# The in-projection and convolution of the next 256 tokens, issued between the steps of the scan of the current ones

### What does this kernel compute?

```python
def _mamba2(x, W_in, conv_w, conv_b, dt_bias, A_log, Dskip, norm_w, W_out):
    zxbcdt = x @ W_in.T
    z = zxbcdt[..., :D_INNER]
    xBC = zxbcdt[..., D_INNER:D_INNER + CONV_DIM]
    dt = jax.nn.softplus(zxbcdt[..., D_INNER + CONV_DIM:] + dt_bias)
    ...
    xBC = jax.nn.silu(jnp.transpose(xBC + conv_b[None, :, None], (0, 2, 1)))
    ...
    def step(state, inp):
        dA_t, dt_t, B_t, C_t, x_t = inp
        dBx = jnp.einsum('bh,bn,bhp->bhpn', dt_t, B_t, x_t)
        state = state * dA_t[:, :, None, None] + dBx
        return (state, jnp.einsum('bhpn,bn->bhp', state, C_t))
    ...
    y = _rmsnorm(y * jax.nn.silu(z), norm_w)
    return y @ W_out.T
```

### What does the change do?

The feed of the next group becomes a list of 56 quanta: 1 for the normalised input, 35 for the products, 1 for dt, 18 for the convolutions, 1 for the halo copies. In each `j4` iteration of the scan `pop_q` emits two quanta ahead of the Y matmuls and two at the iteration's end; what is left after the second chunk is emitted there. The feed of the first group of each direction stays ahead of the loop. The soft barrier goes. The PSUM banks `IPB` and `GB` serve the feed, so the CP broadcast has one bank (`CPB`) and its emission moves behind the reads of the CP before it. `zsil` and one tile of `cvo` are doubled. `ynorm` and `dtraw` go: the normalised output is written over `yg2`, and a chunk's VectorE work waits for the stores of the chunk before.

```diff
-        zsil = [B.alloc(f"zsil_{i}", [128, 256], BF16) for i in range(NINNER_CH)]
+        zsilp = [[B.alloc(f"zsil_{j}_{i}", [128, 256], BF16) for i in range(NINNER_CH)]
+                 for j in range(2)]
         cvo = [B.alloc(f"cvo_{i}", [128, 256], BF16) for i in range(NCONV_CH)]
+        cvo17p = [cvo[17], B.alloc("cvo17x", [128, 256], BF16)]
...
-        dtraw = B.alloc("dtraw", [32, 256], F32)
...
-        ynorm = [B.alloc(f"ynorm_{i}", [128, 128], BF16) for i in range(NINNER_CH)]
...
-        for gi_, g in enumerate(groups):
+        chunks = (0, 1) if d == 0 else (1, 0)
+        feeds = {}
+        scan_done = [(0, 0), (0, 0)]
+
+        def emit_feed(g, gpar, q, war):
...
-            B.soft_barrier()
-            P.wait('v', vs, max(hz, aneg_tok))
...
+            def quantum_rhs():
+                B.bank_write(GB)
+                P.wait('t', ss, rms_tok)
+                rbtok = None
+                for j in range(2):
+                    rep = bass.AP(rms_rstd, tt0 + j, [[16, 128], [0, 128]])
+                    rbtok = ti(lambda e, r=rep, j=j: e.matmul(
+                        GB.t[:, j * 128:(j + 1) * 128], r, idf[:],
+                        start=True, stop=True, is_transpose=True))
+                B.bank_written(GB, rbtok)
+                B.bank_read(GB, 'v')
+                P.wait('v', vs, max(hz0, aneg_tok))
+                P.wait('v', ts, war['rhs_t'])
+                rt = []
+                for c in range(NCH):
+                    rt.append(vi(lambda e, c=c, gsl=gsl: e.scalar_tensor_tensor(
+                        rhs16[c][:], xnb[c][:, gsl], l1par[:, 50 + c:51 + c], GB.t[:, 0:256],
+                        ALU.mult, ALU.mult)))
+                B.bank_read_done(GB, 'v', rt[-1])
+                out['rhs'] = rt
+            q.append(quantum_rhs)
...
+                def quantum_ip(fo=fo):
+                    bank = (IPB, GB)[fo % 2]
+                    B.bank_write(bank)
+                    lo = fo * 128
+                    hi = min(lo + 128, D_IN_PROJ)
+                    mm = hi - lo
+                    mtok = None
+                    for c in range(NCH):
+                        P.wait('t', win_toks[c][0], win_toks[c][1])
+                        P.wait('t', vs, out['rhs'][c])
+                        fn = (lambda e, lo=lo, hi=hi, mm=mm, c=c, bank=bank: e.matmul(
+                            bank.t[0:mm, 0:256], winb[c][:, lo:hi],
+                            rhs16[c][:], start=(c == 0), stop=(c == NCH - 1)))
+                        if c == NCH - 1:
+                            mtok = ti(fn)
+                        else:
+                            P.t(fn)
+                    out['mt'][fo] = mtok
+                    B.bank_written(bank, mtok)
+                    if fo < 16:
+                        B.bank_read(bank, 's')
+                        P.wait('s', vs, war['zs_v'])
+                        etok = si(lambda e, fo=fo, bank=bank, zsil=zsil: e.activation(
+                            zsil[fo][:], bank.t[:, 0:256], AF.Silu))
+                        B.bank_read_done(bank, 's', etok)
+                        out['zs'][fo] = etok
+                    elif fo < 34:
+                        B.bank_read(bank, 's')
+                        P.wait('s', ts, war['raw_t'])
+                        P.wait('s', gs, war['hz_g'])
+                        etok = si(lambda e, fo=fo, bank=bank: e.activation(
+                            rawb[fo - 16][:, raw_off:raw_off + 256], bank.t[:, 0:256], AF.Identity))
+                        B.bank_read_done(bank, 's', etok)
+                        out['raw'][fo - 16] = etok
                     else:
+                        B.bank_read(bank, 'v')
+                        P.wait('v', ss, war['dt_s'])
+                        P.wait('v', ts, war['dtt_t'])
+                        dte = vi(lambda e, bank=bank: e.tensor_copy(
+                            dtbuf[:, 0:256], bank.t[0:32, 0:256]))
+                        B.bank_read_done(bank, 'v', dte)
+                        out['dte'] = dte
+                q.append(quantum_ip)
...
+            def quantum_dt():
+                P.wait('s', vs, out['dte'])
+                P.wait('s', ts, war['dtt_t'])
+                P.s(lambda e: e.activation(dtbuf[:, 0:256], dtbuf[:, 0:256], AF.Exp,
+                                           bias=dtb_sb[:, 0:1]))
+                P.s(lambda e: e.drain())
+                P.s(lambda e: e.add(dtbuf[:, 0:256], dtbuf[:, 0:256], 1.0))
+                P.s(lambda e: e.drain())
+                P.s(lambda e: e.activation(dtbuf[:, 0:256], dtbuf[:, 0:256], AF.Ln))
+                P.s(lambda e: e.drain())
+                dt_tok = si(lambda e: e.activation(dtbuf[:, 256:512], dtbuf[:, 0:256], AF.Ln))
+                P.wait('v', ss, dt_tok)
+                P.wait('v', vs, aneg_tok)
+                P.wait('v', ts, war['dtt_t'])
+                dta_tok = vi(lambda e: e.tensor_scalar(
+                    dtbuf[:, 512:768], dtbuf[:, 0:256], alog_sb[:, 1:2], None, ALU.mult))
+                out['dt_tok'] = dt_tok
+                out['dta_tok'] = dta_tok
+            q.append(quantum_dt)
...
+            for cc in range(NCONV_CH):
+                def quantum_cv(cc=cc):
+                    bank = (IPB, GB)[cc % 2]
+                    B.bank_write(bank)
+                    P.wait('t', cd_toks[cc][0], cd_toks[cc][1])
+                    P.wait('t', ss, out['raw'][cc])
+                    P.wait('t', gs, war['hz_g'])
+                    mtok = None
+                    for j in range(D_CONV):
+                        off = j if d == 0 else 3 - j
+                        fn = (lambda e, cc=cc, j=j, off=off, bank=bank: e.matmul(
+                            bank.t[:, 0:256], cdiag[cc][:, j * 128:(j + 1) * 128],
+                            rawb[cc][:, off:off + 256], start=(j == 0), stop=(j == D_CONV - 1)))
+                        if j == D_CONV - 1:
+                            mtok = ti(fn)
+                        else:
+                            P.t(fn)
+                    out['cvmt'] = mtok
+                    B.bank_written(bank, mtok)
                     B.bank_read(bank, 's')
+                    if cc == 17:
+                        P.wait('s', ts, war['cvo17_t'])
+                        P.wait('s', vs, war['cvo17_v'])
+                        cdst = cvo17p[gpar]
+                    else:
+                        P.wait('s', ts, war['cvo_t'])
+                        P.wait('s', vs, war['cvo_v'])
+                        cdst = cvo[cc]
+                    etok = si(lambda e, cc=cc, bank=bank, cdst=cdst: e.activation(
+                        cdst[:], bank.t[:, 0:256], AF.Silu, bias=l1par[:, cc:cc + 1]))
                     B.bank_read_done(bank, 's', etok)
+                    out['cv'][cc] = etok
+                q.append(quantum_cv)
...
+            def quantum_hz():
+                hzt = 0
+                for i in range(NCONV_CH):
+                    P.wait('g', ss, out['cv'][i])
+                    if d == 0:
+                        hzt = gi(lambda e, i=i: e.tensor_copy(rawb[i][:, 0:3], rawb[i][:, 256:259]))
                     else:
+                        hzt = gi(lambda e, i=i: e.tensor_copy(rawb[i][:, 256:259], rawb[i][:, 0:3]))
+                out['hz'] = hzt
+            q.append(quantum_hz)
+            return out
+
+        war0 = dict(rhs_t=0, zs_v=0, raw_t=0, hz_g=0, dt_s=0, dtt_t=0,
+                    cvo_t=0, cvo_v=0, cvo17_t=0, cvo17_v=0)
+        pre_q = []
+        feeds[0] = emit_feed(groups[0], 0, pre_q, war0)
+        for q_ in pre_q:
+            q_()
+
+        for gi_, g in enumerate(groups):
+            feed = feeds[gi_]
+            spar = gi_ % 2
+            zsil_s = zsilp[spar]
+            cvo17_s = cvo17p[spar]
             setup_out = {}
...
+            setup_done = (ts.n, vs.n)
+
+            braid = []
+            if gi_ + 1 < len(groups):
+                war = dict(
+                    rhs_t=feed['mt'][NIN_CH - 1],
+                    zs_v=scan_done[(gi_ + 1) % 2][1],
+                    raw_t=feed['cvmt'],
+                    hz_g=feed['hz'],
+                    dt_s=feed['dt_tok'],
+                    dtt_t=max(setup_out[0]['t1'], setup_out[1]['t1']),
+                    cvo_t=setup_done[0], cvo_v=setup_done[1],
+                    cvo17_t=scan_done[(gi_ + 1) % 2][0],
+                    cvo17_v=scan_done[(gi_ + 1) % 2][1])
+                feeds[gi_ + 1] = emit_feed(groups[gi_ + 1], (gi_ + 1) % 2, braid, war)
+
+            def pop_q(n):
+                for _ in range(n):
+                    if braid:
+                        braid.pop(0)()
+
             for ki, k in enumerate(chunks):
                 par = ki
                 csl = slice(k * 128, (k + 1) * 128)
@@ -1075,10 +1150,11 @@
                 Bnat = Bnat2[par]
                 xdnat = xdnat2[par]
                 cvod = cvod2[par]
-                def emit_b1cp(j4):
+                if ystash_toks:
```

(90 more changed lines are left out.)

### What does the profiler show before the change?

One profiled execution on the slowest core, in us unless ns is written; L12 is line 12 of the kernel. 1 busy time (PEld: TensorE's weight loads), 2 busy tenths in 40 slices (PEclk: granted clock), 3 DMA queues, 4 the chain that ended last, 5 costly groups with the idle time before them and its releaser, 6 DMA issues.

```text
span 7447.9 us, 88010 instructions; the slowest of 8 cores (7414.0 to 7447.9 us)
## 1 busy us (share of the span) xinstructions
PE 5084.6 (68%) x28288; PEld 2704.2 (36%) x28288; DVE 2895.5 (39%) x8318; ACT 1591.0 (21%) x3570; POOL 276.2 (4%) x712
## 2 busy tenths in 40 slices
PE   2666666799246666666456665664576899999998
PEld 1222221344134444444344444443232444444443
DVE  3333333354634444444344444444023333333332
ACT  0444434212122222222122222221000111111110
POOL 0000000001000000000000000000001000000000
PEclk9888888899666666666666666666788999999999
DMA  2000000244230000000400000001423122112221
GB/s 56 6 6 6 10 11 2 32 74 78 63 56 5 5 6 7 7 7 7 67 7 7 7 7 7 7 7 31 100 62 56 19 35 35 35 34 36 36 38 51
DMA packets 161114, 209.18 MB, mean 28 GB/s; under 512 B 86560, under 2 KB 107936, under 8 KB 152480
## 3 DMA queue, kind: packets, MB, share of 16 engines
q0 software_dynamic: 60480, 133.87, 10.8%
q1 hardware_dynamic: 100192, 69.69, 3.2%
HBM read 301.68 MB, written 33.55 MB: 45 GB/s over the span
## 4 chain that ended last, share of the span: by engine, by line
PE 53%; DVE 19%; issue 8%; DVEq 7%; DMA 7%; ACT 3%; POOL 1%; SPq 1%; ACTq 0%; POOLq 0%
PE pb L1486 7%; PE pb L930 7%; PE pb L1438 5%; PE pb L1451 5%; PE pb L587 5%; PE pb L1286 3%; PE pb L739 3%; PE pb L500 3%; PE pb L702 3%; DMA w2b<-w 2%; DVE yg L1200 2%; PE pb L562 2%; DVE Sall L1189 2%; DVEq L1208 2%; PE pb L976 2%
## 5 line engine op out<-in xcount | busy, mean ns | idle before, releaser
L575 ACT ACTIVATE Ebuf<-pb 128x512 bf16<-128x512 f32 x1024 | 519.5, 595 | 780.9 <-PE pb L567 778.1
L930 PE MATMUL pb<-mrhs,winb 128*128 128x256 bf16 (+1 forms) x4480 | 528.0, 282 | 148.2 <-DMA cdiag<-convdiag 95.4
L1486 PE MATMUL pb<-ge,w2b 128*128 128x512 bf16 x2304 | 517.9, 387 | 110.6 <-DMA w2b<-w 64.9
L1438 PE MATMUL pb<-xnb,w13b 128*128 128x512 bf16 x2304 | 546.0, 380 | 0.0
L1451 PE MATMUL pb<-xnb,w13b 128*128 128x512 bf16 x2304 | 544.7, 379 | 0.0
L1119 ACT ACTIVATE Lp<-pb,sct 128x128 bf16<-128x128 f32 x1024 | 292.7, 368 | 1152.0 <-PE pb L1092 1055.9
L930 PEld LDWEIGHTS pb<-mrhs,winb 128*128 128x128 bf16 (+1 forms) x4480 | 448.5, 101 | 229.6 <-issue 164.9
L1463 ACT ACTIVATE moe_s<-pb 128x512 bf16<-128x512 f32 x288 | 172.0, 597 | 1446.0 <-PE pb L1438 1431.7
L1467 DVE TENSOR_TENSOR ge<-moe_s,pb 128x512 bf16<-128x512 bf16 x288 | 198.2, 688 | 672.4 <-PE pb L1451 672.4
L1148 PE MATMUL pb<-GL,xdnat 128*64 128x128 bf16 x512 | 138.5, 270 | 405.0 <-DVE Sall L1192 205.2
L587 PE MATMUL pb<-Ebuf,vnat 128*65 128x512 bf16 x1024 | 389.8, 395 | 31.1 <-ACT Ebuf L575 19.2
(11 more groups left out here) (191 smaller groups left out, 7812.6 us busy)
## 6 DMA issues: line engine op xcount, KB each, us to landing
w13b<-w POOLq DMA_DIRECT2D x144, 256.0 KB, 13.7
w2b<-w POOLq DMA_DIRECT2D x72, 256.0 KB, 21.7
winb<-win POOLq DMA_DIRECT2D x16, 1096.0 KB, 32.7
wfcb<-wfc POOLq DMA_DIRECT2D x64, 256.0 KB, 3.7
wpjb<-wproj POOLq DMA_DIRECT2D x16, 1024.0 KB, 8.4
ydram<-ynorm SPq DMA_DIRECT2D x512, 32.0 KB, 1.6
ynt<-ydram SPq DMA_DIRECT2D x128, 128.0 KB, 2.6
x<-xT SPq DMA_DIRECT2D x8, 1024.0 KB, 16.3
```

What stands on the lines that cost most here:

```text
L575: stok = si(lambda e, eb=eb, bank=bank: e.activation(eb[:], bank.t[:], AF.Exp, bias=-12.0, scale=0.125))
L930: fn = (lambda e, lo=lo, hi=hi, mm=mm, c=c, bank=bank: e.matmul(bank.t[0:mm, 0:256], winb[c][:, lo:hi], rhs16[c][:], start=(c == 0), stop= ...
L1438: fn = (lambda e, hc=hc, dc=dc, tb=tb, cur=cur: e.matmul(RA.t[:], w13b[cur][:, (0 * 8 + hc) * 1024 + dc * 128: (0 * 8 + hc) * 1024 + (dc + ...
L1486: fn = (lambda e, dc=dc, hc=hc, bank=bank: e.matmul(bank.t[:], w2b[:, dc * 1024 + hc * 128:dc * 1024 + (hc + 1) * 128], ge16[hc][:], start ...
```

### How long did it take before?

| what | before |
|---|---|
| time, median of 2 runs | 7823.15 us (7802.24 to 7844.05) |
| the profiled execution, its own time | 7449.39 us |
| its span | 7447.9 us |
| TensorE matmuls busy, whole span | 68% |
| VectorE busy, whole span | 39% |
| ScalarE busy, whole span | 21% |
| 4000 to 4800 us (the mixer): TensorE busy | 486.24 of 800 us |
| there: VectorE busy | 388.92 us |
| there: ScalarE busy | 198.46 us |
| there: granted TensorE clock | 0.66 |

### Faster or slower?

Change in run time: +8.3%.

The kernel with the change takes 1.0827 times as long as the one before, 95% interval 1.0801 to 1.0854. Its median is 8248.72 us over 11 executions, against 7673.92 us over 10 of the kernel before. Some executions of every kernel here are lengthened on one die (four of the eight cores), sometimes on both, by a lower granted clock, so the ratio and all times from here on are those of undisturbed executions, dies and cores: 7440 to 7454 us before, 8046 to 8073 us after. That is some 610 us more.

What follows compares the result with a forecast made beforehand. Time was taken to go stage by stage, the scan bound by a VectorE-TensorE chain with in-order queues. Per group 75 + 5 + 8 - 49 = 39 us, times 14, plus some 35, about 560 us more: 8340 us, range 7950 to 8600.

Steps and rivals of the forecast that it cites:

- 14 x 39 and 35: Whole kernel: 39 us growth per steady group, times 14, plus some 35 us for the last groups; about 560 us.
- ScalarE's Exp lost its lead: Iteration's end on ScalarE: next Exp follows the product evictions, 4.6 us against about 1.3 of overlapped VectorE work, 3.3 more.
- The feed leaves the line: Between scans: the feed from first Silu's table load to last convolution's eviction leaves, 48.9 us for 14 of 16 feeds.
- The scan grows by more: Scan of a group: 14 filled and 2 empty iterations add about 75 us, normalising the input and dt some 5.
- A steady group's growth: Per steady group: 75 + 5 + 8 - 49 = 39 us more.
- The last group of each direction: Last groups: some 35 us more in all.
- The step that failed: the clock: TensorE: denser matmuls might raise the clock above the mixer's 0.66 and make the loss less; no size given.
- The single CP bank and the stores: Scan: empty iterations come to 6.8 us; at the second chunk 16 store issues and the landing cost about 8 us.
- The strongest case for the other side: Scan: quanta mostly fill TensorE's waits, loop grows only 15 us a group, about 7350 us; faster had chance 0.11.

### Why was the prediction right?

The forecast was slower, to 8340 us with a range of 7950 to 8600 us, and 560 us of growth; measured were a median of 8248.72 us and about 610 us of growth. The direction came from asking what stands before what in each in-order queue, not from busy shares. The levels agree in part by luck: 8340 less 560 starts from 7780 us, which no row gives (the kernel before had a median of 7823.15 us over 2 executions and of 7673.92 over 10), and the prediction's own terms, 14 x 39 and 35, add up to 581 and not to 560. The growth is what can be compared.

- **The main cause: ScalarE's Exp lost its lead.** Before, the Exp that makes `Lp` (the decay factors that VectorE reads first in each iteration) ran an iteration ahead. The change puts the evictions of the interleaved products before it in ScalarE's queue, and those wait for TensorE. VectorE's wait for `Lp` rose from 39.8 to 666.6 us. With Exp emitted ahead of these evictions and all else of the change kept, the kernel took 7258 us instead of 8052, less than the 7450 us before the change, and the wait was 36.8 us. The prediction had this step: two products, an eviction, a table load and Exp in a row, 4.6 us. Measured is 4.84 us (from the first of these matmuls at 3148.99 to Exp's end at 3153.83).
- **The feed leaves the line.** Predicted were 48.9 us a group. Outside the scan a group shrank by 54.7 us, from 89.0 to 34.3 (189.5 less 100.5 us from the first Exp to the second chunk's norm, then 228.8 less 194.5).
- **The scan grows by more.** Predicted were 75 us for the iterations and 5 for the rest, 80 in all; the scan grew by 94.0 us, of which 8.9 are the stores, so 85. The iterations with Silu products were put at 11.5 us and took 12.5 to 13.75 in the stretch read; those with Identity products or convolutions were put at 10 to 11 and took 9.6 to 13.0. A steady group's growth, 39 us predicted, is 39.3 us: two misses of 5 to 6 us cancel, which is luck. The last group of each direction, whose scan has nothing to interleave, grew from 91.3 and 92.2 to 109.3 and 109.6 us from its first to its last read of `Lp`, 35 us in all, as predicted. 14 x 39.3 and these 35 us are 585 of the 610 us.
- **The step that failed: the clock.** The prediction said that denser matmuls might raise it and make the loss less. Over 4000 to 4800 us the mean granted clock is 0.68, against 0.66 before, but other matmuls now run at the lower level. TensorE waits 3.86 us for the chain through Exp, and the 16 product matmuls behind that wait run at a granted 0.50, 3.62 us in place of the 1.75 us that the prediction took from the feed; with the CP broadcast ahead of them it is 4.4 us in front of the Y matmuls instead of 2.8 (3141.67 to 3146.10). Over the kernel the product matmuls went from 528.0 to 770.0 us busy. With Exp ahead they take 609.8 us, and the clock is 1.00 through two whole iterations. The Trainium skill, TensorE: Matmul & The Clock Gate, section "HAM oscillation — how this bites in real kernels", describes a loop in which each burst of 16 matmuls starts at the lower clock because of the wait before it, there for a DMA; the trace agrees for a wait on other engines, with 0.50 behind the wait and 1.00 at the iteration's end.
- **The single CP bank and the stores.** An iteration without quanta takes 6.30 us instead of 5.73 (6.8 predicted), and the second chunk waits 8.85 us for 16 stores (8 predicted). With no quantum in the scan and these two kept, the kernel took 7707 us, some 265 more than before; the rows, 0.57 us in 256 iterations and 141.7 us of waits, come to 288.
- **The strongest case for the other side** was that the quanta fill TensorE's waits, which gave about 7350 us, 476 us off. With Exp ahead it comes true in part: 7258 us, some 185 us less than the kernel before, with most iterations with products at 7.0 to 7.6 us. The matmuls did fit, at that price; the order on another engine kept them from it.

How much of the 795 us between the two orders the lower clock would cost by itself is not settled. What is seen on TensorE (core 1 in both) is that its matmuls, the same 28288, are busy 330 us longer with Exp behind (5241.5 against 4911.5 us) and that it is idle 465 us longer. Against the kernel before (5083.6 us busy on core 1) the change adds 636 us there, of which 158 are longer matmuls and 479 idle time. So waiting is the larger part in both, and the clock not a small one. Moving all quanta to the iteration's end was to show the clock's share, but put Exp further back, to 1201.3 us of waits, and took 8229 us.

### What carries over to other kernels?

When work is woven into a loop, write down for every engine, not only for the one whose gaps are to be filled, what now stands ahead of the instruction that opens the next iteration; an instruction that ran an iteration ahead must be emitted ahead of the new work too. Look for the cause at the wait that the chain ends on: here VectorE's wait for `Lp` was 39.8 us before the change, 666.6 with it, 36.8 with Exp emitted ahead and 1201.3 with all quanta at the iteration's end. It told where the fault was and which order was worse, but not by how much: the last step added 535 us of wait and some 180 us of time, and without Silu 218 us of wait less came with 375 us of time less. And count what was given up to make room: without any interleaving in the scan the rest of the change, one bank and one buffer above all, cost 265 us, 43% of the loss.

### What did the runs show of the hardware that was not expected?

A table load's price hung on what stood behind it. With Exp behind the evictions, taking the feed's Silu and with it the loads away gave 375 us; with Exp ahead, all these loads, 140 of them of 1283 ns right before Exp, were worth some 25 us. The Trainium skill, ScalarE: Activation LUTs, section "Table sets: the hidden batching unit", advises to batch calls by table set; in the first order the runs agree, in the second they show next to no gain from it, and there VectorE waits only 36.8 us for Exp in the whole kernel.

The clock fell and rose inside one iteration of 13.75 us: 0.50 for the 16 matmuls behind a wait of 3.86 us, 1.00 for the next 16, 6.4 us later, with the Y and state matmuls between. The fall need not come with the first matmul behind the wait: with all quanta at the iteration's end TensorE waited 3.86 us as well, the CP broadcast and Y matmuls right behind the wait ran at 1.00 (0.62 us for the broadcast, against 1.09), and the 16 product matmuls that began 2.9 us after the wait ran at 0.50 and took 3.57 us. With TensorE's wait at 2.44 us (no Silu in the feed) the 16 matmuls behind it took 1.91 us in some iterations and 3.0 to 3.5 in others.
